# Channel sums of the next samples, spread evenly over the tiles of a convolution

## The edit

From sample 2 on, channels 0 and 1 of a sample are summed beside the last two tiles of the sample two numbers below it, and the other 30 beside tiles 0 to 29 of the sample before it. Sample 1 keeps two sums beside each of the first two tiles of sample 0. The load of a channel follows that of the tile with its own number. The first of the sums beside the last two tiles waits until TensorE has added up the sums before it.

```diff
-        def pooled_beside(t, slot):
-            if fixed(t) and t < 2:
-                return [(2 * t, 0), (2 * t + 1, 1)]
+        def pooled_beside(b, t, slot):
             if fixed(t) and t >= TILES - 2:
+                return [] if fixed(b) and b >= B - 2 else [(b + 2, slot, slot)]
+            if fixed(b) and b == B - 1:
                 return []
-            return [(t + 2, slot)]
+            if fixed(b) and b == 0 and fixed(t) and t < 2:
+                return [(1, 2 * t + s, s) for s in range(2)]
+            return [(b + 1, t + 2, slot)]
...
-            def first_tiles(b):
-                for t in range(4):
-                    sp.wait_ge(x_spread, TILES * b + t - 2)
-                    load_x(b, t, t % 2)
-                    if t < 2 and not (fixed(b) and b == B - 1):
-                        next_channel(b + 1, t, t)
-            def other_tiles(b):
-                for t in (4, 5):
-                    sp.wait_ge(x_spread, TILES * b + t - 2)
-                    load_x(b, t, t % 2)
-                    for s in range(2):
-                        next_channel(b + 1, 2 * t - 6 + s, s)
...
+            def next_tile(b, t, s):
+                sp.wait_ge(x_spread, TILES * b + t - 2)
+                load_x(b, t, s)
+                if fixed(b) and b == B - 1:
+                    return
+                if fixed(b) and b == 0 and fixed(t) and t < 6:
+                    for i in range(2):
+                        next_channel(1, 2 * t - 6 + i, i)
+                else:
                     next_channel(b + 1, t, s)
...
             def pool_next(b, t, slot):
-                if fixed(b) and b == B - 1:
-                    return
-                if fixed(t) and t == 0:
-                    act.wait_ge(pool_total, b + 1)
-                for c, s in pooled_beside(t, slot):
-                    sum_next(b + 1, c, s)
+                if fixed(b) and b == 0 and fixed(t) and t == 0:
+                    act.wait_ge(pool_total, 1)
+                for of, c, s in pooled_beside(b, t, slot):
+                    if fixed(t) and t == TILES - 2:
+                        act.wait_ge(pool_total, b + 2)
+                    sum_next(of, c, s)
```

More of the change, by code:

```diff
@@ L343, in next_channel, with sample @@
                 load_channel(b, c, 2 + s, pool_loaded[s])
-            def first_tiles(b):
-                for t in range(4):
-                    sp.wait_ge(x_spread, TILES * b + t - 2)
-                    load_x(b, t, t % 2)
-                    if t < 2 and not (fixed(b) and b == B - 1):
-                        next_channel(b + 1, t, t)
-            def other_tiles(b):
-                for t in (4, 5):
-                    sp.wait_ge(x_spread, TILES * b + t - 2)
-                    load_x(b, t, t % 2)
-                    for s in range(2):
-                        next_channel(b + 1, 2 * t - 6 + s, s)
-                def tile(t, s):
-                    sp.wait_ge(x_spread, TILES * b + t - 2)
-                    load_x(b, t, s)
+            def next_tile(b, t, s):
[7 more added lines that the diff above has]
+                else:
                     next_channel(b + 1, t, s)
+            def sample(b):
+                for t in range(4 if fixed(b) else 0, 6):
+                    next_tile(b, t, t % 2)
                 with sp.Fori(3, TILES // 2 - 1) as j:
                     for s in range(2):
-                        tile(2 * j + s, s)
+                        next_tile(b, 2 * j + s, s)
                 for t in range(TILES - 2, TILES):
[L370 to L374, removed]
+                    next_tile(b, t, t % 2)
             def last_sample(b):
                 early = [(0, 0, c) for c in range(QUAD)] + [(n, None, c) for n in (1, 2) for c in range(QUAD)]
-                first_tiles(b)
+                for t in range(4):
+                    next_tile(b, t, t % 2)
                 for t in range(TILES):
                     if t + 4 < TILES:
-                        sp.wait_ge(x_spread, TILES * b + t + 2)
-                        load_x(b, t + 4, t % 2)
+                        next_tile(b, t + 4, t % 2)
                     if t == 2:
@@ L407, in _ @@
             load_x(0, 3, 1)
-            other_tiles(0)
+            sample(0)
             with sp.Fori(1, B - 1) as b:
@@ L584, in pool_next, with sample @@
             def pool_next(b, t, slot):
-                if fixed(b) and b == B - 1:
-                    return
-                if fixed(t) and t == 0:
-                    act.wait_ge(pool_total, b + 1)
-                for c, s in pooled_beside(t, slot):
-                    sum_next(b + 1, c, s)
-            all_samples(act, lambda b, i: tiles_of_sample(act, b, lambda b, t, slot: step(b, t, slot, i)))
+                if fixed(b) and b == 0 and fixed(t) and t == 0:
[4 more added lines that the diff above has]
+                    sum_next(of, c, s)
+            def sample(b, i):
+                tiles_of_sample(act, b, lambda b, t, slot: step(b, t, slot, i))
+            sample(0, 0)
+            with act.Fori(1, B // 2) as b:
+                sample(b, 0)
+            with act.Fori(B // 2, B - 2) as b:
+                sample(b, 1)
+            sample(B - 2, 1)
+            sample(B - 1, 1)
             act.wait_ge(varsum_ready, 1)
```

## The computation

```python
pooled = x.mean(axis=(2, 3))
att = softmax(pooled @ w_att.T + b_att, axis=1)
k_comb = einsum('bk,koiuv->boiuv', att, kernels)
out = vmap(conv_one)(x, k_comb)          # 3x3, padding SAME
mean, var = out.mean(axis=(0, 2, 3)), out.var(axis=(0, 2, 3))
out = relu((out - mean) * gamma * rsqrt(var + EPS) + beta)
```

## Baseline

| | before |
|---|---|
| median of 3 runs | 4131.62 us (4131.27 to 4132.08) |
| profiled execution, its own time | 4132.47 us |
| its span | 4130.5 us |
| TensorE matmul busy | 2806.9 us (68%) |
| VectorE busy | 2317.6 us (56%) |
| ScalarE busy | 2749.7 us (67%) |
| channel sums on ScalarE (L480), 128x2048 | 255 of 1918 ns |

### One profiled run, no edit

How to read it: one execution, slowest core, us unless ns; L and a number is a source line. 1 busy time by engine, 2 the same in 40 slices (tenths; PEclk the granted TensorE clock), 3 DMA queues, 4 the chain that set the end, 5 groups by cost and what they waited for, 6 DMA issues and landing times.

```text
span 4130.5 us, 43414 instructions
## 1 busy us (share of the span) xinstructions
PE 2806.9 (68%) x12374; PEld 2321.0 (56%) x12374; DVE 2317.6 (56%) x2784; ACT 2749.7 (67%) x2347; POOL 3.5 (0%) x13
## 2 busy tenths in 40 slices
PE   1999999999999999999999999999100000000000
PEld 1888888888888888888888888888100000000000
DVE  2778887887888888788788878878100000000000
ACT  6877777787777777777777777665545444444444
POOL 0000000000000000000000000000000000000000
PEclk6999999999999999999999999999555555555555
DMA  9999889899988989989998997765999999999999
GB/s 381 303 286 292 283 291 287 275 300 285 293 281 288 291 281 292 286 274 295 286 291 283 288 290 238 256 229 186 400 430 428 428 429 428 428 429 428 428 429 412
DMA packets 294331, 1343.43 MB, mean 325 GB/s; under 512 B 45600, under 2 KB 45856, under 8 KB 181280
## 3 DMA queue, kind: packets, MB, share of 16 engines
q1 hardware_dynamic: 237856, 805.99, 60.4%
q10 hardware_dynamic: 56448, 537.14, 30.8%
HBM read 805.55 MB, written 536.87 MB: 325 GB/s over the span
## 4 chain that ended last, share of the span: by engine, by line
PE 63%; DMA 14%; another core or an unknown queue 10%; ACT 7%; DVE 4%; SPq 1%; issue 1%; ACTq 0%; DVEq 0%
PE ps L960 63%; DMA out_dram<-arena 6%; ACT arena L647 4%; DMA out_dram<-x_tile 4%; ACT x_tile L647 2%; DMA arena<-in_x_dram 2%; DVE stats L784 1%; DVE rest L774 1%; DMA head<-raw_conv 1%; SPq L435 1%; DVE sample_mv L798 1%; ACT arena L480 0%; ACTq L654 0%; DVE head L770 0%
## 5 line engine op out<-in xcount | busy, mean ns | idle before, releaser
L508 ACT ACTIVATE spread_x<-x_tile 64x1024 f32<-64x1024 f32 x1016 | 1162.5, 1144 | 201.1 <-ACT arena L523 185.6
L960 PE MATMUL ps<-rest,w_head 128*128 128x512 f32 x4096 | 1096.4, 389 | 12.1 <-DVE rest L779 12.0
L960 PE MATMUL ps<-head,w_head 128*128 128x512 f32 x4096 | 1096.6, 389 | 0.1
L960 PE MATMUL ps<-head,w_rest 128*128 128x512 f32 x4096 | 1095.6, 389 | 0.0
L960 PEld LDWEIGHTS ps<-rest,w_head 128*128 128x128 f32 x4096 | 768.4, 188 | 174.7 <-DVE rest L779 15.5
L960 PEld LDWEIGHTS ps<-head,w_rest 128*128 128x128 f32 x4096 | 769.3, 188 | 160.4
L960 PEld LDWEIGHTS ps<-head,w_head 128*128 128x128 f32 x4096 | 767.9, 188 | 161.7 <-issue 2.5
L784 DVE BATCH_NORM_STATS2 stats<-arena 128x512 f32 (+1 forms) x1024 | 641.6, 682 | 291.1 <-ACT arena L523 290.3
L523 ACT ACTIVATE arena<-ps 128x1024 f32<-128x1024 f32 x512 | 520.2, 1020 | 426.6 <-PE ps L960 425.6
L774 DVE TENSOR_TENSOR rest<-spread_x,head 128x2048 fp32r<-128x2048 f32 x256 | 586.9, 2293 | 8.5
L480 ACT ACTIVATE arena<-arena 128x2048 f32<-128x2048 f32 x255 | 489.1, 1918 | 51.8 <-DMA arena<-in_x_dram 46.6
(11 more groups left out here) (94 smaller groups left out, 327.2 us busy)
## 6 DMA issues: line engine op xcount, KB each, us to landing
arena<-in_x_dram SPq DMA_DIRECT2D x256, 1024.0 KB, 9.7
raw_conv<-arena ACTq DMA_DIRECT2D x256, 1024.0 KB, 9.7
x_tile<-in_x_dram SPq DMA_DIRECT2D x2032, 128.0 KB, 3.1
out_dram<-arena ACTq DMA_DIRECT2D x82, 2048.0 KB, 14.6
ahead<-raw_conv SPq DMA_DIRECT2D x30, 4096.0 KB, 69.2
out_dram<-x_tile ACTq DMA_DIRECT2D x41, 2048.0 KB, 14.6
head<-raw_conv SPq DMA_DIRECT2D x14, 4096.0 KB, 69.1
rest<-raw_conv SPq DMA_DIRECT2D x14, 4096.0 KB, 69.2
```

Source lines behind the costliest of these rows:

```text
L508: last = nc.scalar.activation(to, of, ACT.Copy)
L960: last = nc.tensor.matmul(ps[:, 4 * slot + bank, :], w[:, s, :], part[:, s % 2, row:row + 2, :].rearrange("p w c -> p (w c)"), start=(i == ...
```

## On the chip

The edit hardly moved the run time (+0.14%).

| | before | after |
|---|---|---|
| median of 20 runs | 4131.16 us (4129.78 to 4133.62) | 4136.93 us (4134.25 to 4139.34) |
| ratio to before | | 1.0014, interval 1.0008 to 1.0020 |
| span of the profiled execution | 4130.5 us | 4135.2 us |

The kernel became 5.8 us slower, 0.14%. By the interval it is 3.3 to 8.3 us.

A forecast was written before the change was run, and what follows sets the result against it. The prediction took TensorE as the bound while the convolution runs. About 0 for the removed sums and 6 x 1.1 = 6.6 us for the added ones gave 4138 us, 0.16% longer, range 4131.5 to 4141.5.

The forecast's parts named there:

- The sum of 6.6 us: Changes of sample: added sums make w_rest and VectorE's chain to the third tile later, 6 x 1.1 = 6.6 us in all.
- The sums taken from the first two tiles are worth about nothing: First two tiles of samples 1 to 6: removed ScalarE sums are off the path, since VectorE ends the wait; about 0.
- The sum ahead of the exponential passes into VectorE's chain: Last but one tile: ScalarE's 1.92 us sum precedes copy and exponential, delaying w_rest and VectorE's unbroken chain by 1.1 us.
- 1.1 us at each of six changes of sample: Last but one tile to third tile: 1.92 - 0.82 = 1.1 us later, at six of seven changes of sample.
- The way to the other side: First two tiles: steadier loads, earlier copies shorten VectorE's chain, recovering most of 12.0 us; about 4122 us; chance of faster 0.06.

## Afterwards

### Why the prediction was right

The forecast was 4138 us, 6.6 us slower; the median came out 5.8 us slower, at 4136.9 us. The mechanism was the one forecast. The sum of 6.6 us was too high for the traces, which show 4.5 us; that the medians came nearer to it is owed to 1.3 us that no step of the forecast accounts for.

The main cause: in the last but one tile of a sample ScalarE now sums a channel (1.92 us) ahead of the exponential of the softmax. VectorE waits for that exponential, 3.23 us instead of 1.45 us, and it has no idle time from there to the third tile of the next sample but 0.82 us ahead of w_rest, the instruction that makes the rest of the new weights; so it reaches that tile 0.86 us late. The TensorE, which is the bound, waits there 2.31 us instead of 1.68 us, having already lost some 0.2 us in the first tile to the same delay. With the sum behind the exponential and everything else of the change in place, the kernel took 4131.66 us, the time of before (4130.52 us in those runs). With a pass of the same size put ahead of the exponential in the kernel before, it took 4137.36 us.

- *The sums taken from the first two tiles are worth about nothing.* Right. VectorE, not ScalarE, ends the wait at the third tile: the last sample, beside which nothing was summed, restarted as late as the others in the kernel before (350.41 us after the restart ahead of it, against 350.64 us). With most of VectorE's aggregation of the statistics left out, TensorE no longer waited there at all. ScalarE's wait for channel loads fell by 18 us (46.6 to 28.5), all of it off the path.
- *The sum ahead of the exponential passes into VectorE's chain.* Right. The Trainium skill, page "PSUM — Partial Sum Buffer", section "Engine vs sequencer instructions", says that the queues of ScalarE and VectorE are strictly first in, first out. The trace agrees: the logits were ready at 1137.77 us, but the exponential started at 1140.60, behind the sum and a copy.
- *1.1 us at each of six changes of sample* (a sum of 1.92 us less 0.82 us of slack). The mechanism held and the size was too high, in both terms. The wait for the exponential grew by 1.78 us instead of 1.92, and the slack ahead of w_rest took up 0.91 us instead of 0.82, so an ordinary sample became 0.85 us longer (351.49 against 350.64). At the changes to samples 1 and 5 the slack was larger (VectorE idled 1.07 and 1.10 us ahead of w_rest there in the kernel before), and the cost was 0.6 us. From the first restart to the last the trace has 4.5 us more than before.
- *The way to the other side, steadier loads and earlier copies recovering most of the 12 us.* It did not happen: with the sum moved behind the exponential these were in place, and the time stayed at that of before.

The 4.5 us of the traces and the 5.8 us of the medians are both within the interval of 3.3 to 8.3 us. In some executions TensorE loses a further 1.6 us in a stretch at half clock (below). Each of the two traces has one such stretch, so they cancel in the 4.5 us; how much of the 1.3 us is due to them in the medians is open, since only one execution of each kernel was profiled.

### What to carry to other kernels

Work that is moved to an engine's "free" place can cost time where that engine's next result is awaited, however idle the engine is elsewhere: put it behind the short instruction that another engine waits for, not ahead of it. Before levelling out a load, look which engine ends the wait beside it; here the two sums beside each of a sample's first tiles were plain to see, but the wait ended on VectorE, and a sample that had no sums beside it showed much the same wait (1.51 us against 1.68). In this kernel the cost of a delay was its length less the idle time on its way to the bound, and a second delay at the same place found that idle time used up: the first pass of 1.92 us made a sample 0.86 us longer, and a second one, added behind it as a test, 1.90 us more, and the lost clock told below on top.

### What the hardware showed that was not expected

A wait of TensorE of about 2 us sometimes costs more than itself: behind it the granted clock stands at half for about eight matmuls, and 1.5 to 1.6 us are lost. It can be seen in windows just behind the wait at the third tile. The kernel before, at the changes to samples 3 and 5 (waits of 1.68 and 1.96 us):

```profile
1173.90:1177.20 3.30, 3.30 (x15) 1.00 1.04 290
1875.40:1878.70 3.30, 3.28 (x8) 0.55 1.02 363
```

The kernel after, at the changes to samples 1 and 3 (2.30 and 2.31 us):

```profile
473.40:476.70 3.30, 3.30 (x8) 0.51 0.94 285
1178.00:1181.30 3.30, 3.30 (x15) 1.00 0.95 300
```

The fourth number is the granted clock: 1.00 is the upper level, 2.4 GHz, and about 0.5 the lower, 1.2 GHz. Waits of the same length (2.30 and 2.31 us) went both ways. In the kernel before with nothing but a pass of the sum's size added, six waits of 2.31 to 2.36 us went by without such a stretch, and in the changed kernel with the sum moved behind the exponential a wait of 1.96 us did too. With a second such pass added behind the sum, still ahead of the exponential, TensorE also waited 1.58 to 1.75 us in the first tile of samples 1 to 6 (the clock stayed up behind that), some 24 us ahead of the 2.3 us at the third; there the clock fell in five of these six samples. The Trainium skill, page "TensorE: Matmul & The Clock Gate", section "What's actually happening", says that the clock is gated to half by default and that recent activity releases it, and of a kernel's first matmuls that the number of slow ones varies from run to run. The traces agree with the first part in that during the convolutions the clock stood at half only behind a wait of TensorE, and at full level again after some eight matmuls. What decided which of the waits brought it down no run here shows.
